# A fused attention and FP4 feed-forward kernel: a new weight load phase, and a new order of every engine's instruction list

## The edit

In the load phase GpSimd no longer makes the scaled values of the first two parts of w_down; DVE makes them, as it already did for the others. DVE takes all six block maxima of w_gate and w_up first, and makes the two parts of values, and only then the scale parts of w_down and the small factors. The lists of every engine are rearranged, for the steps before tile 0 and for those after; no operation of a step is added or taken away.

```diff
@@ gpsimd, load phase
-            def down(r):
-                for dst, src, inv in down_halves(r, h[:, r, :]):
-                    last = pool.tensor_tensor(dst, src, inv, ALU.mult)
-                last.then_inc(wv_ok, 1)
...
             low(0); low(1); low(2); low(3)
-            po.wait_ge(inv_ok, 1)
-            down(0); down(1)
             all_max(6, 4, 6)
@@ vector, load phase
+            inverses(d_scale, d_inv)
             vec.tensor_reduce(wmp[:, 6:7], d_scale, AX.X, ALU.max).then_inc(w_max, 1)
             ve.wait_ge(w_max, 5)
-            inverses(d_scale, d_inv)
...
-            pair_maxima(0); pair_maxima(1)
-            ve.wait_ge(w_all, 2)
-            factor(6, 7, True)
-            done(vec.tensor_scalar(d_fac, d_scale, wfa[:, 6:7], None, ALU.mult))
-            scale_parts(d_fac, d_tmp, d_parts, 2)
-            # un, bcol, bvB, boB
-            for c in range(2, NCH):
-                pair_maxima(c)
...
+            for c in range(NCH):
+                pair_maxima(c)
+            value(0)
...
+            vec.tensor_tensor(wmp[:, 4:6], wmx[:, 0:2], wmx[:, 2:4], ALU.max).then_inc(w_max, 1)
+            value(1)
+            ve.wait_ge(w_all, 2)
+            factor(6, 7, False)
+            done(vec.tensor_scalar(d_fac, d_scale, wfa[:, 6:7], None, ALU.mult))
+            scale_parts(d_fac, d_tmp, d_parts, 2)
+            # un, bcol, bvB, boB
@@ sync, steps from tile 0 on
-                    loads(); keys(); store(); queries(); side(); hidden_t(); rows_t(); probs_t(0); probs_t(1)
+                    loads(); side(); store(); keys(); queries(); hidden_t(); rows_t(); probs_t(0); probs_t(1)
                     quantised_t()
@@ gpsimd, the same steps
-                    softmax(0); softmax(1); queries_low(); hidden_parts(); norm1(); mask_term(); norm2()
+                    softmax(0); softmax(1); queries_low(); mask_term(); hidden_parts(); norm1(); norm2()
                     softmax(2); softmax(3); row_parts(); keys_values_low()
@@ scalar, the same steps
-                    exps(0); exps(1); weights(0); exps(2); exps(3); attention_hi(); queries()
-                    hidden_magnitude(); weights(1); silu(0); weights(2); silu(1); silu(2); weights(3)
-                    prob_hi(0); silu(3); silu(4); rows_hi(); context_hi(); row_magnitude(); prob_hi(1)
-                    values_hi(); silu(5); keys()
+                    exps(0); exps(1); exps(2); attention_hi(); weights(0); queries(); hidden_magnitude()
+                    silu(0); silu(1); exps(3); silu(2); prob_hi(0); rows_hi(); silu(3); context_hi(); silu(4)
+                    row_magnitude(); weights(1); weights(2); prob_hi(1); keys(); weights(3); silu(5)
+                    values_hi()
@@ vector, the same steps
-                    inverse(0); output(); hidden_scales(); inverse(1); weights(0); inverse(2); h_values()
-                    weights(1); h_row(); attention_low(); rows_in(); h_rounding(); weights(2); mult(0); mult(1)
-                    h_to_grid(); middle(); h_products(); rows_normal(); mult(2); middle_norm(); prob_low(0)
-                    mult(3); maxima(0); inverse(3); normal2(); weights(3); row_scales(); rows_low(); x_values()
-                    values_f32(); mult(4); context_low(); maxima(1); x_rounding(); prob_low(1); x_to_grid()
-                    mult(5); x_products(); maxima(2); maxima(3); values_low()
+                    inverse(0); weights(0); output(); hidden_scales(); inverse(1); weights(1); h_values()
+                    attention_low(); h_row(); rows_in(); h_rounding(); mult(0); inverse(2); mult(1)
+                    h_to_grid(); middle(); h_products(); rows_normal(); middle_norm(); mult(2); inverse(3)
+                    prob_low(0); rows_low(); mult(3); normal2(); row_scales(); weights(2); values_f32()
+                    context_low(); x_values(); maxima(0); maxima(1); x_rounding(); prob_low(1); values_low()
+                    x_to_grid(); mult(4); weights(3); x_products(); mult(5); maxima(2); maxima(3)
@@ tensor, the same steps
-                    query_projection(); attend(0); attend(1); attend(2); attend(3); weights(0); f1(0); f1(1)
-                    output_projection(); weights(1); f1(2); f1(3); scores(0); f1(4); context_t(); scores(1)
-                    keys_values(); f1(5); scores(2); down(0, 0, 4); down(1, 4, 8); weights(2); weights(3)
-                    scores(3); down(2, 8, IT)
+                    query_projection(); weights(0); attend(0); attend(1); attend(2); attend(3); weights(1)
+                    f1(0); f1(1); output_projection(); f1(2); f1(3); context_t(); keys_values(); f1(4)
+                    scores(0); scores(1); f1(5); down(0, 0, 4); weights(2); down(1, 4, 8); scores(2); scores(3)
+                    down(2, 8, IT); weights(3)
...
```

More of the change, by code:

```diff
@@ L245, in program @@
         g_part = sem("g_part")
-        wv_ok, wd_ok, wa_ok, wz_step = sem("wv_ok"), sem("wd_ok"), sem("wa_ok"), sem("wz_step")
+        wd_ok, wa_ok, wz_step = sem("wd_ok"), sem("wa_ok"), sem("wz_step")
         wt_pe, wt_out = sem("wt_pe"), sem("wt_out")
@@ L553, in step @@
                 elif T.begun():
-                    loads(); keys(); store(); queries(); side(); hidden_t(); rows_t(); probs_t(0); probs_t(1)
+                    loads(); side(); store(); keys(); queries(); hidden_t(); rows_t(); probs_t(0); probs_t(1)
                     quantised_t()
                 else:
-                    side(); keys(); queries(); probs_t(0); rows_t(); store(); probs_t(1); quantised_t()
-                    hidden_t(); loads()
+                    keys(); side(); queries(); hidden_t(); probs_t(0); rows_t(); probs_t(1); loads()
+                    quantised_t(); store()
             run(sp, step)
@@ L697, in step @@
                 if T.begun():
-                    softmax(0); softmax(1); queries_low(); hidden_parts(); norm1(); mask_term(); norm2()
+                    softmax(0); softmax(1); queries_low(); mask_term(); hidden_parts(); norm1(); norm2()
                     softmax(2); softmax(3); row_parts(); keys_values_low()
                 else:
-                    softmax(0); mask_term(); queries_low(); softmax(1); norm1(); norm2(); softmax(2)
-                    softmax(3); hidden_parts(); keys_values_low(); row_parts()
+                    softmax(0); hidden_parts(); queries_low(); norm1(); keys_values_low(); softmax(1); norm2()
+                    mask_term(); softmax(2); softmax(3); row_parts()
             run(po, step)
@@ L728, in magnitude @@
             def magnitude(k, a, v):
[L730 to L733, removed]
+                ac.wait_ge(wd_ok, k + 1)
                 if k:
@@ L902, in step @@
                 if T.begun():
-                    exps(0); exps(1); weights(0); exps(2); exps(3); attention_hi(); queries()
-                    hidden_magnitude(); weights(1); silu(0); weights(2); silu(1); silu(2); weights(3)
-                    prob_hi(0); silu(3); silu(4); rows_hi(); context_hi(); row_magnitude(); prob_hi(1)
-                    values_hi(); silu(5); keys()
-                else:
[L908 to L911, removed]
+                    exps(0); exps(1); exps(2); attention_hi(); weights(0); queries(); hidden_magnitude()
+                    silu(0); silu(1); exps(3); silu(2); prob_hi(0); rows_hi(); silu(3); context_hi(); silu(4)
+                    row_magnitude(); weights(1); weights(2); prob_hi(1); keys(); weights(3); silu(5)
+                    values_hi()
+                else:
+                    exps(0); exps(1); exps(2); silu(0); queries(); attention_hi(); weights(0); exps(3)
+                    weights(1); prob_hi(0); rows_hi(); silu(1); hidden_magnitude(); weights(2); silu(2)
+                    values_hi(); context_hi(); row_magnitude(); silu(3); prob_hi(1); silu(4); keys(); silu(5)
+                    weights(3)
             run(ac, step)
@@ L1027, in _ @@
[L1027 to L1033, removed]
@@ L1034, in _ @@
-            done(vec.reciprocal(g_inv0, g_scale))
             def value(k):
-                if k >= KT + 2:
+                if k < 2:
+                    ve.wait_ge(inv_ok, 1)
+                elif k >= KT + 2:
                     ve.wait_ge(wz_step, 4 * (k - 2) + 2)
@@ L1058, in value, with pair_maxima @@
                     last.then_inc(wd_ok, 1)
+            def pair_maxima(c):
+                n = CH[c] * BLOCK // P * 2
+                ve.wait_ge(gu_in[c], 16 * n)
+                block_max(g_scale[:, c * 4 * XB:(c * 4 + n) * XB], wgu32(4 * c, n))
+            whole = 4 * XB * FULL
+            for c in range(NCH):
+                pair_maxima(c)
+            value(0)
+            done(vec.tensor_reduce(wmx[:, 0:2], g_scale[:, 0:whole].rearrange("p (c g x) -> p g c x", g=2, c=FULL),
+                                   AX.XY, ALU.max))
+            done(vec.tensor_reduce(wmx[:, 2:4], g_scale[:, whole:].rearrange("p (g x) -> p g x", g=2),
+                                   AX.X, ALU.max))
```

(39 more changed lines are left out.)

## What the kernel has to compute

```python
x = x + tanh(g_xattn) * attn(layernorm(x), ctx, ctx, group_prob, mask)   # 16 heads of 32
# attn: softmax(q k^T / sqrt(32) + mask term) * group_prob, then v, then wo
x = x + tanh(g_ffn) * ffn(layernorm(x))
# ffn: fp4_linear(silu(fp4_linear(x, w_gate)) * fp4_linear(x, w_up), w_down)
def fp4_linear(x, w):        # 512 -> 1408 (gate, up), 1408 -> 512 (down)
    return fp4(x) @ fp4(w).T # fp4: blocks of 16 along the last axis, scale = max|.|/6,
                             # values rounded to 0, .5, 1, 1.5, 2, 3, 4, 6
```

## Where the time went without the edit

| | |
|---|---|
| median of 3 | 2187.78 us (2183.07 to 2188.32) |
| profiled execution | 2192.93 us, span 2191.1 us |
| PE busy | 1966.0 us (90%) |
| DVE busy | 2002.3 us (91%) |
| ACT busy | 1270.4 us (58%) |
| POOL busy | 1383.5 us (63%) |
| PE busy in 40 equal slices (tenths) | 0245899999999999999999999999999999999986 |
| DVE busy in 40 equal slices (tenths) | 7999799999999899999999999999999899998984 |

### Profiler output for the unedited kernel

The page is one execution under the profiler, slowest core; times in us unless marked ns, Lnnn a source line. Parts: engine busy times, 40 slices in busy tenths (PEclk is TensorE's granted clock), DMA queues, the critical chain, the costliest instruction groups (busy, mean ns, idle before and its releaser), DMA issues.

```text
span 2191.1 us, 47733 instructions
## 1 busy us (share of the span) xinstructions
PE 1966.0 (90%) x15944; PEld 1106.2 (50%) x15944; DVE 2002.3 (91%) x4988; ACT 1270.4 (58%) x3432; POOL 1383.5 (63%) x1507
## 2 busy tenths in 40 slices
PE   0245899999999999999999999999999999999986
PEld 0133455555555555555555555555555555555542
DVE  7999799999999899999999999999999899998984
ACT  3256566665666556665666556665656656665530
POOL 3225667676666666776767666776766666676641
PEclk9867999999999999999999999999999999999998
DMA  7013465665556555665556655556556655666442
GB/s 254 23 27 65 86 118 115 124 119 110 113 118 120 106 111 115 124 119 115 112 121 113 120 109 114 116 122 127 105 115 109 120 106 111 116 119 118 99 75 46
DMA packets 678406, 239.77 MB, mean 109 GB/s; under 512 B 623504, under 2 KB 654224, under 8 KB 678160
## 3 DMA queue, kind: packets, MB, share of 16 engines
q1 hardware_dynamic: 676393, 235.94, 54.5%
q10 hardware_dynamic: 1767, 0.78, 0.1%
HBM read 41.95 MB, written 16.78 MB: 27 GB/s over the span
## 4 chain that ended last, share of the span: by engine, by line
PE 29%; SPq 20%; DVE 18%; POOL 9%; issue 7%; DMA 6%; ACT 3%; POOLq 0%; DVEq 0%; ACTq 0%
SPq L534 9%; SPq L548 5%; PE ps_d L1434 5%; PE ps_f L1322 5%; PE ps_f L1323 4%; PE ps_f L1324 4%; POOL se L644 3%; DMA xqT<-xhl 3%; PE ps_d L1438 2%; POOL se L640 2%; SPq L495 2%; DVE se L1151 2%; DMA gp<-in_fside_BxSxS 2%; POOL neg L655 2%; DVE ph L1188 1%
## 5 line engine op out<-in xcount | busy, mean ns | idle before, releaser
L1322 PE MATMUL ps_f<-WGU,xqT 128*128 128x512 f16 (+1 forms) x1536 | 560.9, 365 | 18.4 <-DMA xqT<-xhl 14.4
L1323 PE MATMUL ps_f<-WGU,xqT 128*128 128x512 f16 (+1 forms) x1536 | 559.5, 364 | 0.0
L1324 PE MATMUL ps_f<-WGU,xqT 128*128 128x512 f16 (+1 forms) x1536 | 559.4, 364 | 0.0
L794 ACT ACTIVATE sg<-ps_f,un 128x256 f32<-128x256 f32 (+1 forms) x384 | 169.3, 454 | 554.9 <-PE ps_f L1324 553.7
L826 ACT ACTIVATE se<-se,nmax 128x120 f32<-128x120 f32 x1024 | 389.5, 386 | 0.7
L640 POOL TENSOR_TENSOR se<-se,gp 128x480 f32<-128x480 f32 x256 | 308.2, 1204 | 121.4 <-ACT se L826 121.4
L644 POOL TENSOR_TENSOR se<-se,rden 128x480 f32<-128x480 f32 x256 | 290.6, 1135 | 96.8 <-DVE rden L1181 74.8
L1434 PE MATMUL ps_d<-WD,ha 128*128 128x512 f16 x1408 | 326.4, 381 | 10.8 <-DMA ha<-hhl 10.8
L1151 DVE CUSTOM_DVE_ANT_0 se<-ps_s,neg 128x120 f32<-128x120 f32 x1024 | 221.7, 276 | 31.3 <-POOL neg L655 29.2
L1322 PEld LDWEIGHTS ps_f<-WGU,xqT 128*128 128x128 f16 x1536 | 151.0, 98 | 171.4 <-DMA xqT<-xhl 18.1
L1324 PEld LDWEIGHTS ps_f<-WGU,xqT 128*128 128x128 f16 x1536 | 151.1, 98 | 157.5 <-issue 6.0
(11 more groups left out here) (175 smaller groups left out, 4534.2 us busy)
## 6 DMA issues: line engine op xcount, KB each, us to landing
xin<-in_x SPq DMA_DIRECT2D x64, 256.0 KB, 3.0
qs<-qhi SPq DMA_DIRECT2D x512, 32.0 KB, 1.8
out_rows<-x SPq DMA_DIRECT2D x64, 256.0 KB, 3.2
qs<-qlo SPq DMA_DIRECT2D x256, 32.0 KB, 1.8
mraw<-in_mask_BxSxS_ik SPq DMA_DIRECT2D x64, 60.0 KB, 1.9
gp<-in_fside_BxSxS SPq DMA_DIRECT2D x64, 60.0 KB, 1.9
ks<-khi SPq DMA_DIRECT2D x128, 30.0 KB, 1.9
cx<-in_ctx SPq DMA_DIRECT2D x15, 240.0 KB, 3.5
```

The costliest lines, as they stand in the source:

```text
L1322: mm(out_, a[0], b[0], start=first, stop=False)
L1323: mm(out_, a[0], b[1], start=False, stop=False)
L1324: return mm(out_, a[1], b[0], start=False, stop=last)
```

## Expected

The prediction took TensorE as the bound in the steps from tile 0 on and VectorE before them. Its sum was 2187.8 - 15 (steps) - 5 (start) = 2168 us, range 2138 to 2210.

## Timing with the edit

New time over old: 0.9918, so faster.

The changed kernel takes 2173.66 us (median of 3, 2171.5 to 2174.48) against 2187.78 us: 14.1 us less. The ratio is 0.9918, with a 95% interval of 0.9894 to 0.9943.

A forecast was written before the change was run, and what follows sets the result against it.

The forecast's parts named there:

- The bound: Steps from tile 0 on, about 1900 us: TensorE bounds, busy 489.6 of 500 us, so at most about 2% can be won.
- its two waits for transfers: TensorE's waits in 500 us of steps: 5.2 us for spread queries before scores, 4.4 us for quantised rows before feed-forward.
- 15 us as what the lists give back: Steps from tile 0 on: the new lists win back 15 us of some 39 us of TensorE's idle time.
- 40% of the idle time: Steps from tile 0 on: the share of TensorE's idle time expected back, about 40%, or 15 us.
- The start: Load phase before tile 0, bounded by VectorE: net 5 us off.
- 14 us saved on the stretched operations: Load phase: VectorE's group moved behind the block maxima, to when GpSimd has finished, saves 14 us.
- 4 us for the values that VectorE takes over: Load phase: VectorE now makes w_down values that GpSimd made before, costing about 4 us.
- 5 us of waiting for the last weights: Load phase: the block maxima, now first, must wait for the last weights to land, costing about 5 us.
- the other term: Steps from tile 0 on: the 15 us of TensorE's idle time that the new lists were to give back.
- The stretching itself: Load phase: GpSimd's work stretches simple VectorE operations; a 128x352 tensor_scalar takes 4.08 us beside it, 0.34 us alone.
- The feared way to a slower kernel: ScalarE's exps(3) between silu(1) and silu(2), two more table loads: 0.7 us per step, near 2212 us; less likely, slower 0.24.
- the three moves that the forecast named: Steps: scores(0) one feed-forward chunk later, x_products ahead of mult(5), SyncE fetching the mask before the query copies; together 15 us.

## Review

### Why the forecast was right in direction and range, and where it missed

- **The main cause.** The gain comes from the new instruction lists of the steps from tile 0 on: these lists alone, on the old load phase, took the kernel from 2188.4 to 2174.0 us, and the whole change measured 14.1 us. Kernels in which only idle memsets were added or the semaphores renumbered moved by 6 us at most (the lowest ratio is 0.9974, against 0.9933 for the lists). The lists took TensorE's waits for SyncE's transfers from 48 to 15 us (11 in the changed kernel). The largest sat in each fourth step, in which SyncE issues 12 key copies ahead of the 12 query copies, at 0.6 us each: the scores stood in TensorE's list right where the last copy had not landed (2.12 us of waiting in one of them). With the lists alone this step went from 30.75 to 29.79 us and the other three moved by 0.3 us at most. Putting the scores one chunk earlier again in the changed kernel cost 24 us, with 36.0 us of waits for the query copies; that is more than the 22.7 us before, so the 24 us are not this move's share of the gain.
- **The bound and the size in the steps.** The forecast took TensorE as the bound, its two waits for transfers as the prize, and 15 us as what the lists give back. The bound and the prize were right, and the lists alone gave 14.4 us. That the size fits is in part luck: it was 40% of the idle time, a share for which the forecast gave no working, and it counted the idle time only. In the profiled executions TensorE's idle time in the steps fell by 13.3 us (52.7 to 39.4) and its busy time by another 11.6 us (1888.0 to 1876.4) on the same matmuls. The busy time follows the granted clock: five falls between 270 and 2105 us, each behind a wait, are gone, which is 8.5 us of it, and the rest lies in the first and the last steps. And the forecast left out the new wait: 27.9 us for VectorE's gated product, 3.8 us before. The two omissions went opposite ways.
- **How the gain divides between waiting and clock isn't shown.** The profiled execution before was 5 us slower than the median of its kernel. The new load phase with all the old lists, in the fastest of its six executions, had no clock fall either, and its steps took 1921.6 us with 39 us of waits for transfers; with the new lists alone they took 1920.4 us with 15.4 us of such waits, but 27.2 us for the gated product. What the lists have ahead of it is the median (2174.0 against 2179.3 us): their four executions lie within 3 us, those with the load phase alone within 13 us. Over whole executions, the start included, the mean granted clock was 0.972 to 0.978 in ten of the kernel before and 0.971 to 0.979 in three of the changed one, so no count but that of the profiled executions says that the falls became fewer.
- **The start: this step failed.** The forecast took 5 us off the load phase: 14 us saved on the stretched operations, less 4 us for the values that VectorE takes over, less 5 us of waiting for the last weights. Measured, the quantising started 1.1 us later. The saving was 16.6 us (the seven operations of the group took 20.5 us before, 3.95 after), and the values took 5.2 us. The mis-sized term was the wait: VectorE stood 15.8 us for w_gate and w_up (2.62, 2.88, 4.85 and 5.48 us), 2.5 us before, which is 13.3 us and not 5. The last weights set this stretch, and the stretched operations had run in their shadow. Without the 5 us the forecast's sum is 2173 us; 2173.7 was measured, with the luck in the other term.
- **The stretching itself was read rightly.** A 128x352 tensor_scalar took 4.08 us beside GpSimd and 0.34 us after it; before, VectorE's operations ended at 41.0, 45.1 and 49.4 us, each just behind a GpSimd operation that ended at 40.8, 44.9 and 49.1 us. The Trainium skill, SBUF — State Buffer, section "SBUF: two separate sides", describes an exclusive lock on a port pair that VectorE and GpSimd share, held for a whole instruction; the trace agrees. It also shows which operations to move: block maxima beside GpSimd's splits took 2.29 us, the same as without them.
- **The feared way to a slower kernel didn't come.** Table loads a step did double (33 loads behind the exponentials' line in 500 us, 17 before), but with the exponentials put together again the kernel took 2177.4 us, not less than 2173.7, and the wait for the gated product stayed at 26.7 us. So the added loads and the later exponentials don't make it; the rest of ScalarE's list wasn't tried. The new order on VectorE may, where a wait for GpSimd's part of the hidden values also grew from 0.9 to 41.0 us; no run took either away alone.
- **Of the three moves that the forecast named**, the later scores are shown to be needed. The mask fetched ahead of the copies, with GpSimd's mask term earlier in its list, goes with the end of VectorE's wait for the mask term (29.2 us before, none after), and the earlier x_products go with the shorter wait for the quantised rows (14.4 to 4.7 us); what either is worth alone wasn't tried.
- **What stays open.** The new load phase alone, with all old lists, took 2179.3 us against 2188.4, though its work ends 1.2 us later. Eight memsets of an unused column at the head of the kernel before took 6 us off as well (2184.2 against 2190.3), and 24 took 5. So a change that moves no work can make most of such a gain, by a shift of code for one; that this made the 9 us is likely, not shown. On the new lists it adds nothing that can be measured.

### What to carry to other kernels

Put a consumer in an engine's list by the worst step of the period, not by the usual one: here one step in four issues twice as many copies, and one chunk of distance was worth 24 us in the changed kernel. Move it in all lists together, as moving the first scores back in TensorE's list alone cost 53 us. And before slow operations of a load phase are cleared away, see whether a transfer sets its end: here 13.3 of the 16.6 us saved went into waiting for one.

### What the hardware showed that was not expected

- A wait of TensorE near 2 us can cost more than itself. Behind waits of 1.87, 2.12 and 2.47 us the granted clock fell to its lower level, with matmuls at 0.43 us and not 0.22, for a few us; five falls cost 8.5 us of clock. Behind waits of 2.10 and 2.35 us in the same execution it didn't fall.
- Programs with the same useful work differ by up to 0.43% with idle memsets added or semaphores renumbered: ratios of 0.9974, 0.9985 and 1.0017 to the kernel before. A gain of that size needs such a control before it is put down to the edit.
- Packets of instruction code are in the trace of the DMA engines beside the data's, and all four late landings of query copies in the kernel before had a code packet in their time. The Trainium skill, Runtime: NRT & Kernel Launch, section "Instruction fetch mechanics", calls the cost of crossing a block of code mostly hidden. In this trace what shows is at the transfers beside it: of five landings with a code packet in their time one was on time and four were 0.4 to 1.1 us late. With the semaphores renumbered it was six such landings and one clearly late, so the packet as the cause is likely, not shown.
